# Six slots for raw weights, and plain fp32 values on 32-column tiles in the first attention of a decoder kernel

## The chip, the cores and the metric

One Trainium2 chip, all 8 of its cores. Each core runs the same program: two cores share one of four sequences, and both do its layer 0 whole. The time is device microseconds of the slowest core; a change is judged by the median of its runs.

## What is computed

A post-norm decoder of two layers on x [4, 256, 512] with a context of 64 rows; each layer is self attention, cross attention and a feed-forward with experts, each followed by a layer norm. The change touches layer 0's self attention:

```python
q = (x @ wq_w.T + wq_b).reshape(b, t, 32, 16)
k1 = (x @ wk_w.T + wk_b); v1 = (x @ wv_w.T + wv_b)          # one head of 16 for all 32
scores = jnp.where(causal, jnp.einsum('bqhd,bkd->bhqk', q, k1) / jnp.sqrt(16.), -jnp.inf)
weights = jax.nn.softmax(scores, axis=-1)
attn = jnp.einsum('bhqk,bkd->bqhd', weights, v1).reshape(b, t, 512)
return attn @ wo_w.T + wo_b
x = _layernorm(x + that)
```

## The kernel before

Products keep fp32 accuracy by splitting: an operand is rounded to fp32r (`high`, ScalarE or VectorE), the rest is subtracted (`low`, VectorE or GpSimd), and `products` (L46 to 55) makes three matmuls: high x high, high x low, low x high. All engines run their own lists, ordered by hand, and meet in semaphores.

**Weights** (`Stream`, L67 to 187). SP loads batches of 1 MB, four chunks each, in the order of `weight_batches`: 0 `a0_q`, 1 `a0_o`, 2 `x0_q0`, 3 `x0_q1`, 4 `x0_k0`, 5 `x0_k1`, 6 `x0_v0`, 7 `x0_v1`, 8 `x0_o0`, 9 `x0_q2`, 10 `x0_o1`, 11 `x0_q3` and so on in pairs. Batch b goes to slot b % RAW; before its load SP waits until batch b - RAW is free: a batch that is split is free when its low parts are made (L121, 122), another when TensorE has used it (L125). The first RAW batches go out at the start, ahead of `a0_bo`, `x` and the constants. In the self attention, `a0_o` and `x0_q0` are split one chunk every second unit, from unit 5 on (`beside`); `x0_q1` after all units, by ScalarE and GpSimd.

**Self attention** (`l0_self_attention`). The queries are four chunks of 128 rows (8 heads). A chunk has six units: v = 0, 1 are four heads each of the first 128 tokens (one tile of keys), v = 2 to 5 two heads each of the last 128 (two tiles of keys). The chain of a unit: `scores` (TensorE, bank SB[u % 3]), `maxima` (VectorE), the exponential with its sum (ScalarE, L455, into `pb`), `reciprocal` (VectorE), the scaling `pb` (GpSimd, L387), four transposes into TB[u % 2] (TensorE, L617), `pth` (ScalarE, L445) and `ptl` (VectorE, L519) out of that bank, and `attend` (TensorE). Iteration u of each engine has scores of u, transposes of u - 4 and attend of u - 6 on TensorE; `pth` of u - 5 and the exponential of u on ScalarE; on VectorE the reciprocal of u - 1, `ptl` of u - 5 and the maximum of u + 1.

The values are stored in four strips of 32 stationary columns (`vdh`, `vdl`: 16 columns of values for even heads' rows, 16 for odd ones, zeros between). `attend` multiplies all 128 columns with up to 512 moving ones at once, 3 or 6 matmuls a unit, and of the result OB[qt] only each head's own strip is used. `strip_parts` picks these: `oh` (ScalarE, L477) and `ol` (VectorE, L535) are four instructions of 32x128 each, in iterations u with (u - 7) % 6 in (1, 5).

The query of the next chunk (`query`, 12 matmuls) is made in iteration u % 6 = 1, with `query_high` on ScalarE and `query_low` on VectorE in the same iteration, and `stack` (4 matmuls) in iterations 3 and 5, its copy `qs` on ScalarE in 4 and 5. After the units come `project` (the output product) in parts, and `finish`, its last.

**Boundary.** TensorE's cross attention (`tensor`, after L803) starts with `context(0)` (the context's keys: batches 4, 5, `wait_raw`), `before.finish`, `context(1)` (its values: batches 6, 7), the transposes of the normalised rows of tiles 0 and 1 (L239), and the first query. `context` is plain fp32 on two halves of the array, 64 stationary columns each. VectorE runs `boundary`: output, moments, normalise of tile 0, output and moments of tile 1, low of tile 0, normalise and low of tile 1. GpSimd has the lows of `x0_q1`, then `krs`, then the inverse roots.

Of the kernel before, what the change touches and what calls it, by code (L numbers as in the profile page):

```python
# [22 lines left out]
P = 128  # L23
# [45 lines left out]
class Stream:  # L69
# [4 lines left out]
    CHUNKS, RAW, SPLIT = 4, 4, 4  # L74
# [215 lines left out]
def l0_self_attention(own, k, a):  # L290
# [5 lines left out]
    UN = 6  # L296
# [15 lines left out]
    STRIPS = 4  # L312
    v_rows = sb("v_rows", [P, NT, STRIPS * HD0])
    vdh, vdl = sb("vdh", [P, 2, 2, P], R), sb("vdl", [P, 2, 2, P], R)
# [8 lines left out]
    pth, ptl = sb("pth", [P, 2, 4, P], R), sb("ptl", [P, 2, 4, P], R)  # L323
# [3 lines left out]
    STRIP = 2 * HD0  # L327
# [3 lines left out]
    def strips(t, odd):  # L331
        return t[:, :, odd].rearrange("p k (s r) -> p k s r", r=STRIP)[:, :, :, odd * HD0:(odd + 1) * HD0]

    values = v_rows[:].rearrange("p k (s r) -> p k s r", r=HD0)

    def strip_parts(qt, c):
        for i in range(STRIPS):
            rows = slice(i * STRIP, (i + 1) * STRIP)
            yield OB[qt][rows, i * P:(i + 1) * P], rows, slice(qt * P, (qt + 1) * P)
# [79 lines left out]

    def scalar(act):  # L420
        act.wait_ge(m.kv_in, 16)
        nc.scalar.activation(kvh[:], kvraw, ACT.Copy).then_inc(m.kv_hi, 1)
        for kts, arrived in zip(halves(), x_in):
# [10 lines left out]
        stack_out(act, 0, 0)  # L434
        act.wait_ge(m.vt_ready, 1)
        nc.scalar.activation(v_rows[:], OB[0][:, 0:NT * P].rearrange("p (t n) -> p t n", t=NT)[:, :, STACK:],
                             ACT.Copy).then_inc(m.vt_out, 1)
        stack_out(act, 0, 1)
        for u in range(UB + 8):
            if 5 <= u < UB + 5:  # L440
                i = u - 5
                act.wait_ge(m.t_ready, i + 1)
                if i >= 2:
                    act.wait_ge(m.o_ready, i - 1)
                nc.scalar.activation(pth[:, i % 2], TB[i % 2][:].rearrange("p (n q) -> p n q", q=P),  # L445
                                     ACT.Copy).then_inc(m.t_hi, 1)
# [18 lines left out]
            if u == 1:  # L465
                act.wait_ge(m.vt_out, 1)
                act.wait_ge(m.zeroed, 1)
                for odd in range(2):
                    last = nc.scalar.activation(strips(vdh, odd), values, ACT.Copy)
                last.then_inc(m.vd_hi, 1)  # L470
# [16 lines left out]
    def vector(dve):  # L487
# [22 lines left out]
        for u in range(UB + 8):  # L510
            if 1 <= u < UB + 1:
# [4 lines left out]
            if 5 <= u < UB + 5:  # L516
                i = u - 5
                dve.wait_ge(m.t_hi, i + 1)
                nc.vector.tensor_tensor(ptl[:, i % 2], TB[i % 2][:].rearrange("p (n q) -> p n q", q=P),  # L519
                                        f32(pth[:, i % 2]), ALU.subtract).then_inc(m.t_lo, 1)  # L520

            if u + 1 < UB:
                maxima(dve, u + 1)
            if u < UB and u % UN == 1 and u // UN + 1 < NCH:
                query_low(dve, u // UN + 1)
            if u == 2:
                dve.wait_ge(m.vd_hi, 1)
                for odd in range(2):
                    last = nc.vector.tensor_tensor(strips(vdl, odd), values, f32(strips(vdh, odd)), ALU.subtract)
                last.then_inc(m.vd_lo, 1)  # L530
# [26 lines left out]
    def tensor(pe):  # L557
# [1289 lines left out]
def build(nc, a, out):  # L1847
    with ExitStack() as ctx:
# [228 lines left out]
```

## Time and profile before

| | us |
|---|---|
| median of 3 runs | 555.79 (555.24 to 568.59) |
| the profiled execution | 554.44 |
| its span on the slowest core, 7 | 552.6 (others from 546.1) |

Times in rows are microseconds from the start of that span, means of one instruction are ns. PE is TensorE's matmul, PEld its weight load, DVE VectorE, ACT ScalarE, POOL GpSimd, SP the queue that issues the loads. L54 is `products`. A row's start is exact; the ends of matmuls are modelled, so the distance of two starts tells more of TensorE than a duration.

### The profile page before, as it was taken

What the parts mean: (1) busy time and instruction counts of PE and PEld (TensorE: products, weight loads), DVE (VectorE), ACT (ScalarE), POOL (GpSimd) and SP (SyncE); (2) the same over time, 40 slices, a digit from 0 to 9 for tenths busy, and PEclk for the clock granted to TensorE, in tenths of its full rate; (3) what the DMA queues carried; (4) which work ended last, traced back from release to release, by engine and by line L of the source; (5) the groups of instructions that cost most, each with busy time, mean ns of one, the idle gap of its engine ahead of it and who ended that gap; (6) DMA issues with size and microseconds to landing.
All of it is one profiled execution on the core that took longest, in us unless ns stands there. A gap on an engine that the chain in (4) does not pass through costs nothing.

```text
span 552.6 us, 8403 instructions; the slowest of 8 cores (546.1 to 552.6 us)
## 1 busy us (share of the span) xinstructions
PE 477.2 (86%) x2910; PEld 404.5 (73%) x2910; DVE 288.3 (52%) x643; ACT 305.7 (55%) x834; POOL 316.3 (57%) x282
## 2 busy tenths in 40 slices
PE   2788786699999996757999899999878999999964
PEld 1677673277777774535999799999756999999853
DVE  2378865236555556475256764645636254454533
ACT  2599973156555555132368577677641285666730
POOL 2176754026555559174059687786862076666862
PEclk9989999799999999785999999999989999999987
DMA  7951020714444445311104234324350056444100
GB/s 197 312 154 65 14 77 9 312 59 161 157 170 158 166 163 206 116 34 49 72 1 152 94 138 153 123 107 153 103 200 2 1 168 267 177 154 154 75 0 20
DMA packets 12825, 67.59 MB, mean 122 GB/s; under 512 B 2672, under 2 KB 3184, under 8 KB 5232
## 3 DMA queue, kind: packets, MB, share of 16 engines
q1 hardware_dynamic: 12784, 67.06, 34.3%
q8 instruction: 23, 0.38, 0.2%
q14 instruction: 18, 0.15, 0.1%
HBM read 66.80 MB, written 0.26 MB: 121 GB/s over the span
## 4 chain that ended last, share of the span: by engine, by line
PE 68%; DVE 11%; ACT 8%; POOL 5%; issue 4%; DMA 2%; SPq 1%; POOLq 0%; ACTq 0%; DVEq 0%
PE bank L54 44%; PE bank L1738 5%; POOL w_low L164 4%; PE bank L803 2%; PE bank L793 2%; PE bank L1760 2%; ACT a_pb L455 2%; ACT w_high L150 2%; DMA w_raw<-in_a_wq 1%; DVE a_ol L1416 1%; PE bank L832 1%; PE bank L617 1%; PE bank L264 1%; PE bank L258 1%; DMA w_raw<-in_x_wv 1%
## 5 line engine op out<-in xcount | busy, mean ns | idle before, releaser
L164 POOL TENSOR_TENSOR w_low<-w_raw,w_high 128x512 fp32r<-128x512 f32 x159 | 203.6, 1302 | 53.6 <-ACT w_high L150 53.5
L150 ACT ACTIVATE w_high<-w_raw 128x512 fp32r<-128x512 f32 x152 | 87.2, 632 | 5.3 <-DMA w_raw<-in_a_wq 5.2
L54 PE MATMUL bank<-xT_high,w_high 128*128 128x256 f32 (+1 forms) x176 | 51.4, 292 | 4.3 <-DVE w_low L167 4.2
L54 PE MATMUL bank<-xT_low,w_high 128*128 128x256 f32 (+1 forms) x176 | 50.9, 289 | 0.0
L54 PE MATMUL bank<-xT_high,w_low 128*128 128x256 f32 (+1 forms) x176 | 50.8, 289 | 0.0
L1288 POOL TENSOR_TENSOR a_pb<-a_pb,a_rinv 128x512 f32<-128x512 f32 (+1 forms) x32 | 25.8, 827 | 43.1 <-DVE a_rinv L1403 43.0
L1592 POOL TENSOR_TENSOR x_pb<-x_pb,x_rinv 128x640 f32<-128x640 f32 x16 | 20.1, 1253 | 37.5 <-DVE x_rinv L1701 37.5
L1341 ACT ACTIVATE a_pb<-bank,a_nmax 128x256 f32<-128x256 f32 x64 | 26.5, 419 | 25.8 <-DVE a_nmax L1395 24.6
L54 PEld LDWEIGHTS bank<-xT_high,w_high 128*128 128x128 f32 x176 | 34.3, 195 | 5.1 <-DVE w_low L167 4.5
L387 POOL TENSOR_TENSOR a_pb<-a_pb,a_rinv 128x512 f32<-128x512 f32 x24 | 25.0, 1040 | 20.1 <-DVE a_rinv L515 20.0
L54 PE MATMUL bank<-w_high,a_oh 128*128 128x512 f32 x72 | 30.2, 420 | 5.0 <-DVE a_ol L1417 5.0
L54 PEld LDWEIGHTS bank<-xT_low,w_high 128*128 128x128 f32 x176 | 34.3, 195 | 0.2
L54 PEld LDWEIGHTS bank<-xT_high,w_low 128*128 128x128 f32 x176 | 34.3, 195 | 0.0
L1738 PE MATMUL bank<-x_xT,w_raw 128*128 128x128 f32 x256 | 31.0, 275 | 0.0
L1738 PEld LDWEIGHTS bank<-x_xT,w_raw 128*128 128x128 f32 x256 | 30.3, 192 | 0.0
L455 ACT ACTIVATE a_pb<-bank,a_nmax 128x128 f32<-128x128 f32 (+1 forms) x64 | 26.3, 424 | 5.0 <-DVE a_nmax L484 4.6
L54 PE MATMUL bank<-w_low,a_oh 128*128 128x512 f32 x72 | 28.8, 401 | 0.0
L54 PE MATMUL bank<-w_high,a_ol 128*128 128x512 f32 x72 | 28.7, 399 | 0.0
L54 PE MATMUL bank<-w_high,xT_high 128*128 128x512 f32 (+1 forms) x68 | 28.4, 418 | 0.0
L935 DVE TENSOR_REDUCE x_qv<-x_q 128x4 f32<-128x512 f32 x16 | 10.6, 663 | 32.9 <-ACT x_q L860 32.9
L232 POOL TENSOR_TENSOR n_rs<-n_ve,minus_half 128x1 f32<-128x1 f32 x10 | 5.5, 548 | 38.1 <-DVE n_ve L214 38.1
L54 PE MATMUL bank<-w_high,xT_low 128*128 128x512 f32 (+1 forms) x68 | 26.9, 395 | 0.0
(287 smaller groups left out, 1403.3 us busy)
## 6 DMA issues: line engine op xcount, KB each, us to landing
w_raw<-in_x_wq SPq DMA_DIRECT2D x16, 1024.0 KB, 5.2
w_raw<-in_x_wo SPq DMA_DIRECT2D x16, 1024.0 KB, 5.5
w_raw<-in_a_wo SPq DMA_DIRECT2D x9, 1024.0 KB, 4.9
w_raw<-in_a_wq SPq DMA_DIRECT2D x8, 1024.0 KB, 5.2
w_raw<-in_x_wk SPq DMA_DIRECT2D x3, 1024.0 KB, 4.9
w_raw<-in_x_wv SPq DMA_DIRECT2D x3, 1024.0 KB, 4.9
w_raw<-in_f_w SPq DMA_DIRECT2D x2, 1024.0 KB, 4.8
w_raw<-in_a_wk SPq DMA_DIRECT2D x1, 1024.0 KB, 4.9
```

Source lines behind the costliest of these rows:

```text
L54: last = nc.tensor.matmul(out, lhsT, rhs, start=start and i == 0, stop=stop and i == len(passes) - 1, skip_group_check=cover)
L150: self.nc.scalar.activation(self.high[:, slot, c], raw, ACT.Copy).then_inc(self.m.high_act, 1)
L164: self.nc.gpsimd.tensor_tensor(self.low[:, slot, c], raw, f32(self.high[:, slot, c]), ALU.subtract).then_inc(self.m.low_pool, 1)
L387: nc.gpsimd.tensor_tensor(pv, pv, rinv[:, u % PBUF, 0:n].unsqueeze(2).to_broadcast([P, n, wd]), ALU.mult).then_inc(m.p_done, 1)
L455: last = nc.scalar.activation(pv[:, i], SB[u % 3][:, i * wd:(i + 1) * wd], ACT.Exp, bias=nmax[:, u % PBUF, i:i + 1], accum_out=rsum[:, u % ...
L793: last = nc.tensor.matmul(SB[:, at:at + CTX], qT[:, h, t * P:(t + 1) * P], kT[:, u % QUARTER, u // QUARTER], start=True, stop=True)
L803: last = nc.tensor.matmul(UB[i][half_rows(j), :], vT[:, u % QUARTER, u // QUARTER], w.raw_chunk(f"x0_o{u}", 2 * i + j), start=True, stop=True)
L1288: last = nc.gpsimd.tensor_tensor(pv, pv, rinv[:, p % 2, :, q:q + 1].to_broadcast([P, 2, S - q * P]), ALU.mult)
L1341: last = nc.scalar.activation(pb[:, p % 2, j, q, q * P:], score(j, q), ACT.Exp, bias=nmax[:, p % 2, j, q:q + 1], accum_out=rsum[:, p % 2, ...
L1592: nc.gpsimd.tensor_tensor(pb[:, p % 2], pb[:, p % 2], rinv[:, p % 2].unsqueeze(2).to_broadcast([P, 2, KEYS]), ALU.mult).then_inc(m.p_done, 1)
L1738: last = nc.tensor.matmul(QB[p % 2][:, h * P:(h + 1) * P], weights[:, kt * HD:(kt + 1) * HD], xT[:, kt], start=kt == 0, stop=kt == KT - 1)
L1760: last = nc.tensor.transpose(bank, pb[:, p % 2, j, at:at + n], k.ident[:])
```

## The change

The ring of raw weights gets six slots; `x0`'s context tiles move into memory that layer 1 reuses. In the self attention the values are kept once, in plain fp32 (`vd`, 32 columns for even heads and 32 for odd ones), and the transposed probabilities are copied once (`pt`), by ScalarE for every third unit and by VectorE for the others. `attend` makes four plain fp32 matmuls of 32 stationary by 128 moving columns, each on the strip of the array whose output rows are the head pair's, so OB[qt] is 128x128 and `oh`, `ol` are one instruction each. On VectorE the copy comes first, then the maximum of u + 1, then the reciprocal of u - 1; `query_low` moves from u % 6 = 1 to 2 and `ol` one iteration later.

```diff
-    CHUNKS, RAW, SPLIT = 4, 4, 4
+    CHUNKS, RAW, SPLIT = 4, 6, 4
...
-        for t in (kd, pick_h, pick_l, vdh, vdl):
+        for t in (kd, pick_h, pick_l, vd):
...
+    def by_act(u):
+        return u % 3 == 0
+    def copied(pe, u):
+        on_act = sum(by_act(i) for i in range(u + 1))
+        if on_act:
+            pe.wait_ge(m.out_act, on_act)
+        if u + 1 - on_act:
+            pe.wait_ge(m.out_dve, u + 1 - on_act)
...
-        nc.scalar.activation(v_rows[:], OB[0][:, 0:NT * P].rearrange("p (t n) -> p t n", t=NT)[:, :, STACK:],
-                             ACT.Copy).then_inc(m.vt_out, 1)
+        for odd in range(2):
+            last = nc.scalar.activation(vd[:, :, odd, odd * HD0:(odd + 1) * HD0],
+                                        OB[0][:, 0:NT * P].rearrange("p (t n) -> p t n", t=NT)[:, :, STACK:STACK + HD0],
+                                        ACT.Copy)
+        last.then_inc(m.vd_out, 1)
...
-            if 5 <= u < UB + 5:
+            if 5 <= u < UB + 5 and by_act(u - 5):
...
-                nc.scalar.activation(pth[:, i % 2], TB[i % 2][:].rearrange("p (n q) -> p n q", q=P),
-                                     ACT.Copy).then_inc(m.t_hi, 1)
+                nc.scalar.activation(pt[:, i % 2], TB[i % 2][:].rearrange("p (n q) -> p n q", q=P),
+                                     ACT.Copy).then_inc(m.out_act, 1)
...
-                for bank, rows, cols_ in strip_parts(qt, c):
-                    last = nc.scalar.activation(oh[rows, c, cols_], bank, ACT.Copy)
-                last.then_inc(m.o_hi, 1)
+                nc.scalar.activation(oh[:, c, qt * P:(qt + 1) * P], OB[qt][:, 0:P], ACT.Copy).then_inc(m.o_hi, 1)
...
+            if 5 <= u < UB + 5 and not by_act(u - 5):
+                i = u - 5
+                dve.wait_ge(m.t_ready, i + 1)
+                if i >= 2:
+                    dve.wait_ge(m.o_ready, i - 1)
+                nc.vector.tensor_copy(pt[:, i % 2], TB[i % 2][:].rearrange("p (n q) -> p n q", q=P)).then_inc(
+                    m.out_dve, 1)
+            if u + 1 < UB:
+                maxima(dve, u + 1)
             if 1 <= u < UB + 1:
...
-            if u < UB and u % UN == 1 and u // UN + 1 < NCH:
+            if u < UB and u % UN == 2 and u // UN + 1 < NCH:
                 query_low(dve, u // UN + 1)
...
-            if u >= 7 and (u - 7) % UN in (1, UN - 1):
-                c, qt = (u - 7) // UN, (u - 7) % UN // 4
+            if u >= 8 and (u - 8) % UN in (1, UN - 1):
+                c, qt = (u - 8) // UN, (u - 8) % UN // 4
...
-            pe.wait_ge(m.t_lo, u + 1)
+            copied(pe, u)
...
-                last = products(nc, out, [(vdh[:, kt, odd], vdl[:, kt, odd], pth[:, u % 2, kt::kts],
-                                           ptl[:, u % 2, kt::kts])], start=v in (0, 2) and kt == 0,
-                                stop=v in (1, UN - 1) and kt == kts - 1, cover=True)
+                for i in range(n):
+                    odd, strip = divmod(j + i, STRIPS)
+                    last = nc.tensor.matmul(OB[qt][strip * STRIP:(strip + 1) * STRIP, 0:P], vd[:, kt, odd],
+                                            pt[:, u % 2, i * kts + kt], start=odd == 0 and kt == 0,
+                                            stop=odd == 1 and kt == kts - 1, skip_group_check=True)
```

## Rows read from the trace of the kernel before

**Rows 1.** The head of the page.

```profile
span 552.6 us, 8403 instructions; the slowest of 8 cores (546.1 to 552.6 us)
...
PE 477.2 (86%) x2910; PEld 404.5 (73%) x2910; DVE 288.3 (52%) x643; ACT 305.7 (55%) x834; POOL 316.3 (57%) x282
```

**Rows 2.** Busy time by stretch: length, engines' busy us, granted clock, DMA share, GB/s.

```profile
19.87:36.96 17.09, 13.75 (x66) 11.98 (x67) 9.51 (x23) 13.25 (x52) 9.23 (x9) 0.90 0.77 196
36.96:51.10 14.14, 12.48 (x90) 11.04 (x89) 10.68 (x26) 12.74 (x48) 10.30 (x10) 1.00 0.18 70
...
75.40:87.09 11.69, 11.22 (x69) 9.44 (x68) 6.21 (x15) 5.47 (x17) 4.22 (x3) 1.00 0.01 1
87.09:108.64 21.55, 11.31 (x44) 4.08 (x44) 7.74 (x18) 5.05 (x11) 6.99 (x7) 0.76 0.44 168
```

**Rows 3.** The chain that ended last: start, us, what.

```profile
89.04 4.96 POOL w_low L164 x4
94.02 5.86 DMA w_raw<-in_x_wv
100.01 5.78 PE bank L741 x16
...
121.67 1.87 PE bank L803 x8
...
442.28 1.78 PE bank L1738 x16
```

**Rows 4.** Timeline of TensorE in the loop: start, us, instruction.

```profile
45.77 0.63 PE L617 MATMUL bank<-ident,a_pb 128*128 128x128 f32 x4
46.16 0.37 PE L54 MATMUL bank<-a_pth,a_vdh 128*128 128x256 f32 x1
...
46.95 0.28 PE L581 MATMUL bank<-a_qh,a_pick_h 128*128 128x256 f32 x1
...
47.42 0.40 PE L605 MATMUL bank<-a_caus,ident_r 128*128 128x512 f32 x1
47.65 0.41 PE L608 MATMUL bank<-a_kd,a_qs 128*128 128x256 f32 x2
47.90 0.60 PE L617 MATMUL bank<-ident,a_pb 128*128 128x128 f32 x4
...
51.10 0.28 PE L54 MATMUL bank<-xT_high,w_high 128*128 128x256 f32 x1
...
52.52 0.28 PE L605 MATMUL bank<-a_caus,ident_r 128*128 128x256 f32 x1
```

**Rows 5.** Groups by form, 20 to 88: count, busy us, mean ns, idle before.

```profile
L519 DVE TENSOR_TENSOR a_ptl<-bank,a_pth 128x512 fp32r<-128x512 f32 x24 | 16.3, 680 | 4.5 <-ACT a_pth L445 4.2
...
L445 ACT ACTIVATE a_pth<-bank 128x512 fp32r<-128x512 f32 x24 | 14.6, 607 | 4.6 <-PE bank L54 4.4
...
L477 ACT ACTIVATE a_oh<-bank 32x128 fp32r<-32x128 f32 x31 | 8.2, 265 | 2.1 <-PE bank L54 1.8
L535 DVE TENSOR_TENSOR a_ol<-bank,a_oh 32x128 fp32r<-32x128 f32 x28 | 8.0, 287 | 3.1 <-ACT a_oh L477 2.5
```

**Rows 6.** Who waited for whom, whole span: us in total, times, longest.

```profile
PE bank L741 <- DMA w_raw<-in_x_wv: 8.4, 1, 8.4
```

**Rows 7.** Timeline of SP, which issues the loads.

```profile
35.57 16.34 SPq L130 DMA_DIRECT2D w_raw<-in_x_wk  x2
```

**Rows 8.** Timelines of the boundary on TensorE and VectorE.

```profile
87.09 3.65 PE L741 MATMUL bank<-w_raw,ctx_raw 128*64 128x512 f32 x16
90.67 0.50 PE L54 MATMUL bank<-w_high,a_oh 128*128 128x512 f32 x1
...
95.53 0.55 DVE L218 TENSOR_SCALAR acc<-acc,n_mv,n_rs 128x512 f32<-128x512 f32 x1 [0.87 <-POOL n_rs L232]
...
107.03 0.69 DVE L225 TENSOR_TENSOR xT_low<-bank,xT_high 128x512 fp32r<-128x512 f32 x1 [9.22 <-ACT xT_high L246]
...
108.64 0.48 PE L54 MATMUL bank<-w_high,xT_high 128*128 128x512 f32 x1
```

More of the change, by code:

```diff
@@ L311, in l0_self_attention @@
     kfs, kd = sb("kfs", [STACK, S], R), sb("kd", [P, 2, S], R)
-    STRIPS = 4
-    v_rows = sb("v_rows", [P, NT, STRIPS * HD0])
-    vdh, vdl = sb("vdh", [P, 2, 2, P], R), sb("vdl", [P, 2, 2, P], R)
+    STRIP = 2 * HD0
+    STRIPS = P // STRIP
+    vd = sb("vd", [P, NT, 2, STRIP])
     qh, ql = sb("qh", [P, S], R), sb("ql", [P, S], R)
@@ L326, in l0_self_attention @@
     YB = (SB[0], SB[1])
-    STRIP = 2 * HD0
     HALF = KT // 2
     bias_kv, scale_kv, sign_k, low_k = (cols[:, NCH + i:NCH + i + 1] for i in range(4))
[L331 to L339, printed above, removed]
     m = semaphores(k, "a0", "cst cst2 kv_in x_in0 x_in1 kv_hi kv_lo x_hi x_lo kv_made kv_done kf_hi kd_done "
-                   "vt_ready vt_out cst_split zeroed picks vd_hi vd_lo q_ready q_hi q_lo st_ready st_out s_ready "
-                   "max_done exp_done inv_done p_done t_ready t_hi t_lo o_ready o_hi o_lo y_ready y_done bias_done")
+                   "vt_ready vd_out cst_split zeroed picks q_ready q_hi q_lo st_ready st_out s_ready "
+                   "max_done exp_done inv_done p_done t_ready out_act out_dve o_ready o_hi o_lo y_ready y_done bias_done")
     x_in = (m.x_in0, m.x_in1)
@@ L464, in scalar @@
                     stack_out(act, c, u % UN - 4)
[L465 to L470, printed above, removed]
             if u in (2, 3):
@@ L515, in vector @@
                 nc.vector.reciprocal(rinv[:, i % PBUF, 0:n], rsum[:, i % PBUF, 0:n]).then_inc(m.inv_done, 1)
[L516 to L523, printed above, removed]
-            if u < UB and u % UN == 1 and u // UN + 1 < NCH:
-                query_low(dve, u // UN + 1)
[L526 to L530, printed above, removed]
-            if u >= 7 and (u - 7) % UN in (1, UN - 1):
-                c, qt = (u - 7) // UN, (u - 7) % UN // 4
+            if u < UB and u % UN == 2 and u // UN + 1 < NCH:
+                query_low(dve, u // UN + 1)
+            if u >= 8 and (u - 8) % UN in (1, UN - 1):
+                c, qt = (u - 8) // UN, (u - 8) % UN // 4
                 dve.wait_ge(m.o_hi, c * 2 + qt + 1)
-                for bank, rows, cols_ in strip_parts(qt, c):
-                    last = nc.vector.tensor_tensor(ol[rows, c, cols_], bank, f32(oh[rows, c, cols_]), ALU.subtract)
-                last.then_inc(m.o_lo, 1)
+                tok = slice(qt * P, (qt + 1) * P)
+                nc.vector.tensor_tensor(ol[:, c, tok], OB[qt][:, 0:P], f32(oh[:, c, tok]), ALU.subtract).then_inc(
+                    m.o_lo, 1)
             if u + 2 in beside:
@@ L614, in transpose @@
             if u >= 2:
-                pe.wait_ge(m.t_lo, u - 1)
+                copied(pe, u - 2)
             for i in range(4):
@@ L1883, in build @@
                 n1 = Norm(ctx, k, "n1", k.acc, NT, k.ps[0:2])
-                with ExitStack() as own:
-                    a0, n1.rows_done = l0_self_attention(own, k, a)
                 second_sems = counted(late)
@@ L1888, in build @@
                 n3 = Norm(ctx, k, "n3", k.acc, NT, (k.ps[5], k.ps[1]))
+                context_tiles = l0_context_tiles(early, nc)
+                k.sems, k.taken = early, first_sems
+                with ExitStack() as own:
+                    a0, n1.rows_done = l0_self_attention(own, k, a)
+                k.sems, k.taken = late, second_sems
                 with ExitStack() as own:
```

8 lines of the change are left out of this document (3 added, 5 removed).

## The prediction, made before the change was timed

> **What bounds the kernel now.** First the head of the page [rows 1]: TensorE is busy 86% of a 552.6 us span, no other engine over 57% (the 73% beside it is its own weight load). That is an average over stages, so the next view is the stages side by side [rows 2]. The L0 self attention's loop over 24 units runs from 19.87 to about 75. In its second chunk of six units, 36.96 to 51.10 (14.14 us), ScalarE is busy 12.74, TensorE 12.48 (with modelled ends, so too high), GpSimd 10.30. A tail of 11.69 us follows. Then comes the boundary to the cross attention, 87.09 to 108.64, where TensorE works 11.31 of 21.55 us at a mean clock of 0.76. The chain that ended last shows why [rows 3]: 4.96 us of GpSimd's `w_low`, 5.86 us of a transfer of `x_wv`, then `context(1)` (L741).
>
> In the loop I read TensorE's starts, since its matmuls overlap [rows 4]: four transposes 0.39 (45.77 to 46.16), an attend 0.79 (to 46.95), four stack products 0.47, scores with v < 2 0.48, twelve query products 1.42 (51.10 to 52.52). The scores with v >= 2 are one product of 256 and one of 512 columns, 0.12 (half of the 0.23 from 47.42 to 47.65) and 0.23. A chunk is 6 x 0.79 + 6 x 0.39 + 2 x 0.48 + 4 x 0.35 + 1.42 + 2 x 0.47 = 11.8 us. So ScalarE's 12.74 is the floor of the 14.14, TensorE is 0.9 under it, and the rest is waits.
>
> **The ring (RAW 4 to 6).** SP issues loads in order, and a batch waits for the one RAW places before it. Batch 7, `x0_v1`, waits today for the low parts of batch 3, `x0_q1`; GpSimd ends them at 94.00 and the transfer lands at 99.9 [rows 3]. It is the one weight transfer that TensorE waits for, 8.4 us [rows 6]. With six slots it waits for batch 1, `a0_o`, which is split in units 5 to 11. Today `x0_k1` waits for exactly that, and its issue ends at 35.57 + 16.34 = 51.9 [rows 7], so `x0_v1` lands some 30 us before its use.
>
> What is late next in that place? Count from E, the end of the last attend (87.09). TensorE: `context(0)` 3.6, `finish` 0.8 [rows 8], then `context(1)` at the pitch of `context(0)`, 3.6 instead of 5.78: E + 8.0. GpSimd: ScalarE has one `oh` of 0.3 where four strips took 1.1 (4 x 0.265 [rows 5]), so `x0_q1`'s lows start at E + 1.1 and end at E + 6.1. With 1.6 for the two roots behind them (93.95 to 95.53, where normalise starts, [rows 8]) and 0.55 for normalise, tile 0 is ready at E + 8.2. Its transposes and `xT_high` end at E + 9.5. VectorE meanwhile does output and moments of tile 1, 1.8 us, to E + 10.0, and then `xT_low`. From the start of `xT_low` to the first query product are 108.64 - 107.03 = 1.6 [rows 8]: E + 11.6, against today's E + 21.5. **Gain 9.9.** The two batches added at the start lie behind the weights that the first units need, and ahead of `a0_bo`, `x` and the constants, for which nobody waits before 75. In the cross attention no engine waits for a weight transfer ([rows 6] is the only such wait), so the depth buys nothing there.
>
> **The loop.** ScalarE's copies `pt` are 2 a chunk instead of 6 (4 x 0.50 less by starts; mean 0.61 [rows 5]), and `oh` is one 128-column instruction instead of four: I take 0.3, as a strip of 32x128 has the same 128 columns and takes 0.265. ScalarE: 12.74 - 2.0 - 1.6 = 9.1. VectorE loses six `ptl` and gets four `pt`. A plain copy out of PSUM on VectorE is in no row. The nearest are ScalarE's copy of the same bank, 0.61, and VectorE's subtraction out of it, 0.68 [rows 5]; I take 0.65. With `ol` one instruction for four: 10.68 - 4.1 + 2.6 - 2 x 0.85 = 7.5. GpSimd keeps 10.3.
>
> TensorE: an attend becomes four plain fp32 matmuls with 32 stationary and 128 moving columns, eight records in the trace, since each such matmul shows as two. Full width with 128 columns, L1738, 16 records take 1.78, 0.111 each [rows 3]: with no overlap an attend is 0.89. With 64 stationary and 512 moving columns, on two halves in turn, 16 records of L741 take 3.58 (87.09 to 90.67 [rows 8]) and 8 of L803 1.87 [rows 3]. So one record costs (3.58 - 1.87) / 8 = 0.214 and going in and out 0.16. At full width 512 columns would be 4 x 0.111 = 0.444, so neighbouring halves overlap in pairs. A matmul's own two records share a strip, so pairs are what I expect of 32 columns too: 8 x 0.111 / 2 + 0.16 = **0.61**. The ends are four strips at once, 0.22 + 0.16 = 0.38, and none, 0.89 + 0.16 = 1.05.
> The Trainium skill (TensorEngine Tiling (Array Packing), Key Properties) says that a change of the tiling mode drains the TensorE; that speaks against an attend which stands 24 times between full-width work. The 0.16 above is what the trace shows of it.
>
> TensorE's chunk is then 11.8 - 6 x 0.18 = 10.7, the new floor, over GpSimd's 10.3. Two waits are added. `ol` of a chunk's second half is made an iteration later (u - 8), behind the maximum of the unit whose scores TensorE has just issued, and the attend of v = 2 waits for it: about 0.25 until the scores' own end (a product of 512 columns lasts 0.40 where the next starts after 0.23 [rows 4]) and the semaphore, 0.7 for the maximum, which reads as much as `ptl`, 0.1 for the reciprocal, 0.3 for `ol` and 0.1, less 0.39 of transposes: 1.0 a chunk. `query_low` moves to u % 6 = 2, behind the next unit's maximum, and `stack` waits for it: 0.25 + 0.7 + 0.1 + 0.5 less transposes and attend (1.0), 0.5 a chunk. With 0.3 of other waits the chunk is 12.5, 1.6 less than 14.14. The reciprocal, now behind the maximum, costs nothing: its product is transposed three iterations later. If that cover were gone it would be up to 0.7 a unit, 17 us.
> From the second chunk to 75.40 are 38.4 us, 2.7 chunks: 2.7 x 1.6 = 4.4. The first seven units (17.09 us, ScalarE 13.25 busy [rows 2]) lose `vdh`, `vdl` and two or three ScalarE copies: 1.2. The tail is TensorE end to end (11.22 of 11.69 [rows 2]) with six attends: 6 x 0.18 = 1.1. **Gain 6.7.**
>
> **Sum.** 9.9 + 6.7 = 16.6. The profiled execution took 554.44 with a span of 552.6; so span 536.0, execution 537.8, and against the median of 555.79 (1.35 above the profiled one) **539 us**, 3.0% faster. What follows is the same work, shifted.
>
> **Rivals.**
> 1. *No overlap on the strips.* Attend 1.05: chunk 11.8 + 1.6 + 1.0 of waits, over 14.1, so the loop gains nothing; start 1.0, tail loses 1.6, boundary 9.9: 9.3 in all, 546.5. For it: no row shows 32 columns. Against: L803's pairs [rows 3]. 0.15.
> 2. *Four strips at once.* Attend 0.38, TensorE's chunk 9.3, GpSimd's 10.3 the floor, 11.2 with waits: 2.7 x 2.9 + 1.2 + 6 x 0.41 + 9.9 = 21.4, 534.4. Against: a chunk's four units with v >= 2 have two strips each. 0.14. The Trainium skill (TensorEngine Tiling (Array Packing), Theoretical Speedup) allows 4x for 32 columns, which would be this case.
> 3. *Another wait takes the transfer's place.* If GpSimd's split and roots, or another load, were as late as the transfer is, only the 0.8 of `oh` is left of the 9.9: 7.5, 548.3. Against: GpSimd is done at E + 7.7 by its own durations. 0.08.
> 4. *TensorE's clock falls in the loop: slower than before.* In the first stretch, where TensorE's records cover 13.75 of 17.09 us, the clock is 0.90 [rows 2]. The new waits leave TensorE idle 1.8 of 12.5 us. At 1.2 GHz a chunk is 2 x 10.7 + 1.8 = 23.2, 10.7 more; the gain of 16.6 is gone once 1.6 chunks run so, and with all 2.7 and the tail it is 539 + 29 + 10 = 578. Against: today TensorE has work 11.8 of 14.14 us, a smaller share, at a clock of 1.00. 0.03.
>
> **Numbers.** My case has the remaining 0.60. The range is 532 (rival 2, and 2.4 for a cheaper start) to 547.5 (just past rival 1). Two per cent, about what a measurement of this kernel can tell from no change, ends at 544.7. Faster: 0.60 + 0.14, and 0.04 as part of rivals 1 and 3 lies below 544.7 when the other terms come out well: 0.78. Same: 0.19. Slower: 0.03.
>
> **What would show it.** L741 waits for no transfer, `x_wv` is issued before 75, and from the last attend to the first query product are 11.6 us at a clock near 1. In the loop attends take 0.61 from start to start, chunks 12.5, ScalarE is busy near 75% and TensorE waits for `ol` in the third iteration of a chunk. From the first query product to the end it is 444.0 us (552.6 - 108.64), as before. I am wrong if attends take 0.8 or more, if the chunk stays near 14, if the clock in the loop is below 1.00, or if what follows 108.64 grows.

## The result: 544.4 us, 2.2% faster

The median went from 555.99 to 544.41 us, 11.6 less: ratio 0.9776, 95% interval 0.9755 to 0.9797. It lies inside the predicted range of 532 to 547.5, and 5.4 us over the predicted 539. In two of the five runs of the changed kernel, at 580 us, the cores of one die had a lower clock; the ratio leaves them out, and the median of the other three is 543.89. The profiled execution took 543.89 us, 10.55 less than the one of before. Its head:

```profile
span 542.1 us, 8485 instructions; the slowest of 8 cores (533.5 to 542.1 us)
PE 477.4 (88%) x2982; PEld 397.7 (73%) x2982; DVE 275.9 (51%) x609; ACT 290.3 (54%) x793; POOL 315.9 (58%) x281
```

TensorE works 477 us as before [rows 1]; what went is idle time. The busy time by stretch, columns as in [rows 2] (first seven units, second chunk, rest of the loop, tail from the first output product, boundary):

```profile
19.72:37.09 17.37, 14.31 (x76) 11.74 (x76) 7.87 (x19) 12.32 (x51) 7.39 (x7) 1.00 0.90 270
37.09:51.14 14.05, 12.00 (x111) 8.94 (x107) 9.28 (x22) 9.97 (x41) 10.96 (x11) 1.00 0.46 133
51.14:74.15 23.01, 19.55 (x176) 13.92 (x175) 14.98 (x38) 16.21 (x65) 17.74 (x17) 1.00 0.18 59
74.15:83.21 9.06, 9.04 (x75) 6.42 (x77) 2.47 (x5) 0.77 (x2) 4.11 (x3) 1.00 0.22 89
83.21:95.45 12.24, 9.12 (x43) 3.36 (x44) 6.97 (x15) 4.15 (x8) 7.09 (x7) 1.00 0.32 90
```

The boundary shrank from 21.55 to 12.3 us (`context(0)` starts at 83.14, 0.07 ahead of the last row). The chunk of six units did not: 14.05 against 14.14, though ScalarE does 9.97 in it instead of 12.74. The 14.14 of [rows 2] starts at 36.96, 0.23 ahead of the first query product at 37.19; from query product to query product the chunk was 13.91 and is 13.98.

The 1.00 of the first row is no reading of the clock. By its starts TensorE ran at 1.2 GHz, the lower of its two levels, up to 31: 256 columns take 0.21 (29.36 to 29.58), and from 33.2 on 0.12. Before the change it did so up to 25.8 and again from 33 to 36.

To compare kernels I cut every core's span at starts that all of them have and took the median of the eight cores. The segments, in us: the first query product of chunk 2 to that of chunk 3 ("chunk"); on to the first output projection ("last"); on to `context(0)` ("tail"); on to the first query product of the cross attention ("boundary"); on to `xT_high` of the next norm ("cross 1"); on to the first query product of the second half ("middle"); on to the issue of the output ("end").

| kernel | chunk | last | tail | boundary | cross 1 | middle | end |
|---|---|---|---|---|---|---|---|
| before | 13.91 | 25.87 | 10.13 | 21.46 | 122.58 | 206.13 | 112.43 |
| after | 13.97 | 23.01 | 9.06 | 12.33 | 124.11 | 206.83 | 112.77 |
| e1 ring alone, five slots | 13.90 | 25.86 | 10.10 | 12.42 | 124.34 | 207.53 | 113.23 |
| e2 loop alone, four slots | 13.96 | 23.00 | 9.06 | 20.69 | 123.02 | 206.24 | 113.27 |
| e3 `ol`, `query_low` early | 13.40 | 21.38 | 9.03 | 12.32 | 124.12 | 206.81 | 112.63 |
| e4 rounding on ScalarE | 12.41 | 21.44 | 9.06 | 12.32 | 122.83 | 207.02 | 112.67 |
| e5 reciprocal first | 13.09 | 21.94 | 9.07 | 12.68 | 124.04 | 207.01 | 112.76 |
| e6 edits of e3 and e4 | 11.90 | 20.21 | 9.04 | 12.32 | 124.11 | 207.04 | 113.13 |
| e7 e6, attends in pairs | 12.10 | 19.05 | 8.44 | 12.41 | 124.34 | 205.18 | 113.17 |
| e8 e6, attends cut in two | 13.50 | 21.73 | 9.72 | 12.68 | 124.59 | 206.11 | 113.19 |
| e9 e6, reciprocal first | 11.78 | 20.10 | 9.04 | 12.32 | 124.11 | 207.00 | 111.89 |
| e10 e7, reciprocal first | 11.96 | 19.06 | 8.45 | 12.58 | 124.24 | 205.85 | 113.08 |
| e11 e10 and 12 products | 11.97 | 19.05 | 8.44 | 12.40 | 122.60 | 206.04 | 112.71 |
| e12 after and 12 products | 13.96 | 23.02 | 9.06 | 12.32 | 123.00 | 206.97 | 113.98 |

The account of the change: boundary 9.1, last part 2.9, tail 1.1, chunk nothing: 13.1 gained. Later 1.5 + 0.7 + 0.3 = 2.5 are given back. The part ahead of chunk 2 differs by 0.1; it runs from 29 to 38 us between the cores of any kernel here.

The new instructions of the loop, groups by form, columns as in [rows 5]:

```profile
L625 PE MATMUL bank<-a_pt,a_vd 128*32 128x128 f32 x192 | 12.9, 280 | 1.4 <-DVE a_ol L528 1.4
L513 DVE COPY a_pt<-bank 128x512 f32<-128x512 f32 x16 | 10.9, 680 | 6.3 <-PE bank L625 6.3
...
L475 ACT ACTIVATE a_oh<-bank 128x128 fp32r<-128x128 f32 x8 | 2.3, 285 | 5.1 <-PE bank L625 5.1
```

The copy on VectorE costs 0.68 (0.65 predicted), `oh` 0.285 (0.3). TensorE's timeline in the second chunk, against [rows 4]:

```profile
38.98 0.60 PE L610 MATMUL bank<-ident,a_pb 128*128 128x128 f32 x4
39.51 0.63 PE L625 MATMUL bank<-a_pt,a_vd 128*32 128x128 f32 x8
40.07 0.39 PE L598 MATMUL bank<-a_caus,ident_r 128*128 128x256 f32 x1
40.29 0.39 PE L601 MATMUL bank<-a_kd,a_qs 128*128 128x512 f32 x1
...
41.92 0.39 PE L574 MATMUL bank<-a_qh,a_pick_h 128*128 128x256 f32 x1 [0.24 <-DVE a_ql L397]
...
45.96 0.63 PE L610 MATMUL bank<-ident,a_pb 128*128 128x128 f32 x4 [1.40 <-DVE a_pt L513]
...
48.66 0.43 PE L625 MATMUL bank<-a_pt,a_vd 128*32 128x128 f32 x8
49.01 0.51 PE L598 MATMUL bank<-a_caus,ident_r 128*128 128x512 f32 x1
...
50.16 0.63 PE L610 MATMUL bank<-ident,a_pb 128*128 128x128 f32 x4 [0.41 <-DVE a_pt L513]
...
54.24 0.63 PE L625 MATMUL bank<-a_pt,a_vd 128*32 128x128 f32 x8 [0.70 <-DVE a_ol L528]
```

The kernel before, behind the four transposes at 47.90 [rows 4]:

```profile
48.25 0.48 PE L54 MATMUL bank<-a_pth,a_vdh 128*128 128x512 f32 x1
48.57 0.40 PE L54 MATMUL bank<-a_ptl,a_vdh 128*128 128x512 f32 x1
```

An attend with v >= 2 takes 0.56 from start to start (39.51 to 40.07), one with v < 2 0.35 (48.66 to 49.01). But the four transposes ahead of it now take 0.53 (38.98 to 39.51) instead of 0.35 or 0.36 (before, 47.90 to 48.25; the 0.39 that the prediction read at 45.77 stands behind a short wait), and the first product behind it 0.22 instead of 0.12, or 0.35 instead of 0.23 where it has 512 columns. With these neighbours an attend costs 0.84 for v >= 2 and 0.63 for v < 2, 0.77 in the mean, and it was 0.79.

A part of this need not be the narrow tiles: before the change the first product behind the transposes also took 0.32 (48.25 to 48.57) where one of 512 columns takes 0.23, at full width throughout. So the 0.10 behind the attend may be the step from plain fp32 to fp32r, which no run here separates. The 0.17 ahead of it has no such step.

And a wait of 1.40 us for VectorE's copy is there that no step had named. The marked waits of the chunk are 0.24, 1.40 and 0.41. By starts they are more, as the ends of matmuls are modelled: the transposes at 45.96 come 1.80 behind the product ahead of them, where 0.24 is usual. All waits by starts are 2.5 us; TensorE's own 11.5 (e6, below) and these make the 13.97. The timelines of VectorE and GpSimd at that place:

```profile
43.92 1.30 DVE L152 CAST w_high<-w_raw 128x512 fp32r<-128x512 f32 x1
45.14 0.68 DVE L513 COPY a_pt<-bank 128x512 f32<-128x512 f32 x1
...
43.90 1.04 POOL L376 TENSOR_TENSOR a_pb<-a_pb,a_rinv 128x512 f32<-128x512 f32 x1
```

VectorE's rounding of a quarter of `w_high` takes 1.30 us where it starts 0.02 behind GpSimd's scaling. At 39.87 and 49.01 the same instruction takes 0.40 and 0.41. TensorE waits for the copy behind it.

The boundary, in the chain that ended last (start, us, what):

```profile
83.21 3.61 PE bank L734 x16
86.84 0.61 ACT x_ksq L883
87.47 0.70 DVE x_kss L939
88.22 0.81 issue
89.03 0.69 DVE acc L538
...
90.93 0.55 POOL n_rs L232
...
94.44 0.56 DVE acc L218
95.04 0.66 PE bank L239 x4
```

No transfer and no `w_low` is in it. SP's timeline has the issue of `x_wv` at 37.6:

```profile
37.59 15.81 SPq L130 DMA_DIRECT2D w_raw<-in_x_wv  x2
```

### The profile page after: what moved, and what is told of

It is laid out like the page before. It is cut to its first block, busy times and chain, and to the rows that moved or that the text cites. A ratio compares the mean times of both kernels' runs of the same rounds, so it can differ in the third digit from the quotient of the medians.

```text
span 542.1 us, 8485 instructions; the slowest of 8 cores (533.5 to 542.1 us)
## 1 busy us (share of the span) xinstructions
PE 477.4 (88%) x2982; PEld 397.7 (73%) x2982; DVE 275.9 (51%) x609; ACT 290.3 (54%) x793; POOL 315.9 (58%) x281
## 4 chain that ended last, share of the span: by engine, by line
PE 71%; DVE 12%; ACT 5%; POOL 5%; issue 4%; DMA 1%; SPq 1%; POOLq 0%; ACTq 0%; DVEq 0%
PE bank L54 44%; PE bank L1731 5%; POOL w_low L164 3%; PE bank L796 2%; PE bank L786 2%; PE bank L1753 2%; PE bank L625 2%; DMA w_raw<-in_a_wq 1%; DVE a_ol L1409 1%; ACT w_high L150 1%; PE bank L610 1%; PE bank L258 1%; PE bank L825 1%; PE bank L264 1%; PE bank L259 1%
## 5 line engine op out<-in xcount | busy, mean ns | idle before, releaser
L1281 POOL TENSOR_TENSOR a_pb<-a_pb,a_rinv 128x512 f32<-128x512 f32 (+1 forms) x32 | 25.8, 827 | 43.2 <-DVE a_rinv L1396 43.0
L460 ACT ACTIVATE a_pb<-bank,a_nmax 128x128 f32<-128x128 f32 (+1 forms) x64 | 26.3, 423 | 11.3 <-DVE a_nmax L481 11.1
L481 DVE TENSOR_REDUCE a_nmax<-bank 128x2 f32<-128x512 f32 (+1 forms) x24 | 16.5, 687 | 23.9 <-PE bank L601 23.9
L246 ACT ACTIVATE xT_high<-bank 128x512 fp32r<-128x512 f32 x9 | 5.4, 598 | 41.5 <-PE bank L239 41.5
```

The source lines that it names most:

```text
L460: last = nc.scalar.activation(pv[:, i], SB[u % 3][:, i * wd:(i + 1) * wd], ACT.Exp, bias=nmax[:, u % PBUF, i:i + 1], accum_out=rsum[:, u % ...
L481: nc.vector.tensor_reduce(nmax[:, u % PBUF, 0:n], SB[u % 3][:].rearrange("p (n w) -> p n w", n=n), AX.X, ALU.max, negate=True).then_inc(m. ...
L1281: last = nc.gpsimd.tensor_tensor(pv, pv, rinv[:, p % 2, :, q:q + 1].to_broadcast([P, 2, S - q * P]), ALU.mult)
```

## The experiments

**The two halves alone.** e1 is the kernel before with the context tiles allocated where the change puts them and five slots (six don't fit beside its `pth` and `ptl`).

```diff
-    CHUNKS, RAW, SPLIT = 4, 4, 4
+    CHUNKS, RAW, SPLIT = 4, 5, 4
...
```

> The kernel before with five slots in the ring, and the context tiles where the change puts them (six slots don't fit beside the old value tiles). x0_v1 then waits for the low parts of x0_q0, made in the loop. Theory A (the boundary's gain is the transfer's alone, and has nothing to do with the loop): last attend to first query 12.5 to 13 us where before has 21.5, the loop unchanged (13.9 a chunk), 547 us. Rival (another wait takes its place unless the loop changes too): 552 or more.

549.64 us, ratio 0.987 (0.9836 to 0.9904), between the 547 of the theory and the 552 of the rival. The boundary is the theory's, 12.42 instead of 21.46, and the loop untouched. The gain of 9.0 there is 7.2 in the whole; cross 1 grows by 1.8 and the middle by 1.4. Five slots do in the boundary what six do.

e2 is the changed kernel with four slots (`RAW` 6 to 4).

> The change without its ring: four slots. Theory A: only the loop's last part (2.9 us), the tail (1.0) and the shorter copy of the context ahead of the split (0.8) are gained, 551.5 us, and the boundary keeps its wait for x0_wv. If the 1.5 us that the changed kernel loses in the cross attention come from the ring's earlier transfers, they are absent here and present with the ring alone; if they come from where the clock falls by chance, they are in some cores of either.

551.72 us, ratio 0.9916 (0.9884 to 0.9949). The loop is the changed kernel's to 0.01 us, and the boundary is back at 20.69. By their ratios the halves gain 7.2 and 4.7 us, 11.9 together; both at once gain 12.5. Within their intervals, some 1.9 us each for the halves, they add up. TensorE's clock in the first 8 us of cross 1 is 1.00 on seven of eight cores in e2 and on three in e1: the growth of cross 1 comes with the shorter boundary (more below).

**Why the chunk stood still.** e3 puts `query_low` and `ol` of the changed kernel back where they were.

```diff
-            if u < UB and u % UN == 2 and u // UN + 1 < NCH:
+            if u < UB and u % UN == 1 and u // UN + 1 < NCH:
...
-            if u >= 8 and (u - 8) % UN in (1, UN - 1):
-                c, qt = (u - 8) // UN, (u - 8) % UN // 4
+            if u >= 7 and (u - 7) % UN in (1, UN - 1):
+                c, qt = (u - 7) // UN, (u - 7) % UN // 4
```

> The changed kernel with query_low back at u % 6 = 1 and ol back at iteration u - 7 on VectorE. Theory B (the loop's chunk stayed at 14.0 because of new waits on VectorE's order): TensorE's waits for ol (0.70) and for ql (0.24) are gone, 0.9 us a chunk, 542 us. Rival C (the chunk stayed because every attend on 32-column tiles costs TensorE a change of mode in and out, so that TensorE is the floor): its share of waits is small and comes back elsewhere, 544.

541.66 us, ratio 0.9724 (0.9689 to 0.9758). Chunk 0.6 less, last part 1.6 less. The later `ol` and `query_low` cost, as predicted. The chunk shows less than the 1.5 foretold, as the wait for `ol` is not in it: the attends of this chunk are those of the first one, which wait for no `ol`. It stands at 54.24 and 67.56, 0.70 each, in the last part. Roundings are still stretched here, to 1.11 and 1.24.

e4 leaves the order and moves the roundings of `a0_o` and `x0_q0` from VectorE to ScalarE, which has room now.

```diff
-        return ("high_dve" if name in ("a0_o", "x0_q0") else "high_act",
-                "low_pool")
+        return "high_act", "low_pool"
...
+            if u + 2 in beside:
+                w.split_high(act, *beside[u + 2])
...
-            if u + 2 in beside:
-                w.split_high(dve, *beside[u + 2], "high_dve")
```

> The changed kernel with the roundings of a0_o and x0_q0 made by ScalarE, in the same iterations, in place of VectorE. ScalarE is busy 9.97 of 14.05 us a chunk, so 3 x 0.55 more fit. Theory B: the rounding of 1.3 us that lies beside a GpSimd scaling, and TensorE's wait of 1.40 behind it, go away: 1.4 a chunk in two chunks and some more at the start, 541 us. Rival C: 544, as TensorE is the floor.

539.92 us, ratio 0.9692 (0.9655 to 0.9729). Chunk and last part each lose 1.6, the size of the 1.40 wait; it was the rounding. This is the largest single term of the loop, and it isn't in the diff.

e5 leaves the rounding on VectorE and puts the reciprocal ahead of the next maximum again.

```diff
-            if u + 1 < UB:
-                maxima(dve, u + 1)
             if 1 <= u < UB + 1:
...
+            if u + 1 < UB:
+                maxima(dve, u + 1)
```

> The changed kernel with the reciprocal of u - 1 ahead of the maximum of u + 1 on VectorE, as before the change. My prediction's price for this part is nothing: 544 us, chunk and last part within 0.3 us. Rival: the maxima taken ahead are what lets ScalarE run without waiting; then its waits for maxima (11.1 us over the loop) grow and the loop is 2 us or more longer.

541.44 us, ratio 0.9757 (0.9718 to 0.9796): chunk 0.9 less, last part 1.1. That is neither the nothing of the prediction nor the rival's longer loop. The timelines of VectorE and GpSimd show why:

```profile
42.72 0.42 DVE L152 CAST w_high<-w_raw 128x512 fp32r<-128x512 f32 x1
43.05 0.69 DVE L513 COPY a_pt<-bank 128x512 f32<-128x512 f32 x1
...
41.53 1.04 POOL L376 TENSOR_TENSOR a_pb<-a_pb,a_rinv 128x512 f32<-128x512 f32 x1
43.89 1.04 POOL L376 TENSOR_TENSOR a_pb<-a_pb,a_rinv 128x512 f32<-128x512 f32 x1 [1.32 <-DVE a_rinv L519]
```

The reciprocal releases GpSimd's scaling. Taken early, the scaling ends (42.57) before the rounding starts, which then takes 0.42. Behind the maximum, it falls on the rounding. The place of one 0.15 us instruction decides whether the two meet, and gives back 0.9 of e4's 1.6 in the chunk.

**TensorE's own time, and the change of mode.** e6 has both the edits of e3 and e4.

> The changed kernel with both: VectorE's old places for query_low and ol, and the roundings on ScalarE. Theory B and C together: VectorE's waits go, and TensorE's own 11.9 us a chunk by starts are left as the floor: chunk 12.0 where each alone gave 13.40 and 12.41, last part below 21.4, 539 us or a little less. If only waits mattered (C wrong), the chunk would go to 11 or below.

538.65 us, ratio 0.9696 (0.9668 to 0.9725). Its second chunk on the slowest core (columns as in [rows 2]), and two rows of it:

```profile
37.56:49.50 11.94, 11.87 (x111) 8.98 (x107) 7.42 (x18) 10.99 (x43) 9.98 (x10) 1.00 0.49 146
```

```profile
44.34 0.39 PE L600 MATMUL bank<-a_kd,a_qs 128*128 128x512 f32 x1
44.72 0.63 PE L609 MATMUL bank<-ident,a_pb 128*128 128x128 f32 x4
```

By modelled ends TensorE covers all of it. By starts it waits for VectorE's copy twice more: the transposes at 44.72 come 0.38 behind the product ahead of them and those at 48.59 come 0.47 behind, where 0.24 is usual, and each then takes 0.03 longer. Without this 0.4 TensorE's own time for a chunk is 11.5, against 10.7 in the prediction. Read the same way it was 11.6 before the change. By the ratio e6 is no better than e4: its loop is 1.7 us shorter, but cross 1 is 124.11 where e4 has 122.83. That is the clock in the first 8 us of cross 1, 1.00 on five of eight cores in e4 and on none in e6.

e8 is e6 with each attend cut into two halves, one ahead of the transposes and one behind: the same products, one more change of mode in and out for each unit.

```diff
+            if u >= 6:
+                attend(u - 6, (0,))
...
             if u >= 6:
-                attend(u - 6)
+                attend(u - 6, (1,))
```

> The kernel e6_both with each attend cut in two halves of two matmuls, one ahead of the transposes and one behind. Same matmuls, one more change of mode per unit. Theory C: 24 x 0.25 = 6 us longer than e6_both where TensorE is the floor. Rival (a change costs nothing to speak of): the same time.

545.29 us, ratio 0.9817 (0.9789 to 0.9846). The chunk grows by 1.60 us. TensorE's timeline:

```profile
45.40 0.39 PE L600 MATMUL bank<-a_kd,a_qs 128*128 128x512 f32 x1
45.72 0.41 PE L626 MATMUL bank<-a_pt,a_vd 128*32 128x128 f32 x4
46.06 0.66 PE L609 MATMUL bank<-ident,a_pb 128*128 128x128 f32 x4
46.65 0.41 PE L626 MATMUL bank<-a_pt,a_vd 128*32 128x128 f32 x4
46.99 0.38 PE L573 MATMUL bank<-a_qh,a_pick_h 128*128 128x256 f32 x1
```

With v >= 2 an added change costs 0.27: the product ahead takes 0.32 (45.40 to 45.72) instead of 0.24, the transposes 0.59 (46.06 to 46.65) instead of 0.53, and the two halves 0.34 each where the whole attend took 0.56. With v < 2 it costs 0.48, but there the halves also go on two strips at a time where the whole one had four. This sums to 2.0 a chunk; the 0.4 of waits in e6 goes, which leaves the 1.6. The Trainium skill (TensorEngine Tiling (Array Packing), Key Properties) says that a change of the tiling mode drains the TensorE. These runs agree; a visit more costs 0.27 us.

e7 is e6 with two attends together in every second iteration, which needs four `pt` buffers and leaves room for five slots.

```diff
...
-            if u >= 6:
+            if u >= 7 and u % 2:
+                attend(u - 7)
                 attend(u - 6)
```

> The kernel e6_both with the attends of two units one behind the other in every second iteration, four buffers for pt (five slots in the ring, for the memory). Half as many changes of the tiling mode. Theory C (a change in and out costs 0.25 us: transposes 0.39 to 0.53, first product of the scores 0.12 to 0.22): 12 x 0.25 = 3 us less work for TensorE, loop and time up to 3 us shorter than e6_both. Rival: the 0.56 of an attend are its own matmuls, and pairing saves nothing.

538.58 us, ratio 0.969 (0.9645 to 0.9735): e6's time, where up to 3 us less were foretold. The last part loses 1.16 and the tail 0.60. The chunk doesn't shrink: 12.10, now with waits for the copies.

```profile
47.46 0.63 PE L609 MATMUL bank<-ident,a_pb 128*128 128x128 f32 x4 [0.48 <-DVE a_pt L514]
48.01 0.65 PE L624 MATMUL bank<-a_pt,a_vd 128*32 128x128 f32 x16
48.59 0.39 PE L54 MATMUL bank<-xT_high,w_high 128*128 128x256 f32 x1
```

A pair takes 0.57 to 0.59 (48.01 to 48.59), where two attends alone take 1.12 (v >= 2) or 0.71. So e7 changes two things: it halves the visits, and it puts the matmuls of two units with v >= 2 on four strips. By starts TensorE's own time in the chunk falls from 11.5 to 9.7, 1.2 of it in the attends and 0.6 at their neighbours. The other 2.4 of the chunk are waits.

One estimate fits all these attends: 0.22 for each matmul that a strip has to do (two records at the 0.111 of [rows 3]), strips side by side, and 0.13 once a visit. That makes 0.35 for one matmul a strip (measured 0.34 and 0.35) and 0.57 for two (0.56 to 0.59).

**Is the order worth anything once the rounding is off VectorE?** e9 is e6, e10 is e7, each with the edit of e5.

> The kernel with both the earlier order of ol and query_low and the two roundings on ScalarE, and in it the reciprocal put back ahead of the next unit's maximum. Theory: what the order 'maximum first' cost in the changed kernel was a wait of TensorE for the copies of pt, since it put GpSimd's scaling on top of VectorE's rounding. Here the rounding is on ScalarE and TensorE works 11.90 us a chunk without a wait, so the order is worth nothing more: chunk 11.9, ratio as before, near 0.969. Rival: the order costs in itself, through the reciprocal that GpSimd waits for, wherever the rounding is made: then the chunk stays 11.9 but its last part and tail fall by 1 to 2 us, 537.

538.11 us, ratio 0.9666 (0.9644 to 0.9688). Chunk 11.78 against 11.90, last part 20.10 against 20.21. The rival's 1 to 2 us are not there: the order cost through the rounding.

> The kernel with attends in pairs, and in it the reciprocal put back ahead of the maximum. In the pairs kernel TensorE's own work fell to some 11.1 us a chunk (each pair saves one change of mode in and out), but the chunk stayed 12.10, with waits of 0.74 and 0.47 for VectorE's copies of pt. Theory: these waits stand behind VectorE's maximum and GpSimd's scaling out of step, and go with the earlier reciprocal: chunk 11.4, the loop 1 to 2 us shorter, 537. Rival: the copies of pt are late because VectorE has too much in front of them in any order: chunk 12.1, 538.6 again.

538.18 us, ratio 0.9659 (0.9636 to 0.9681). The theory fell: chunk 11.96, not 11.4, and TensorE still waits 0.35 to 0.67 in it. (TensorE's own time is 9.7, not the 11.1 of the expectation.) The rival, VectorE's copies late in any order, fits. Its trace shows what makes them late, here on VectorE and TensorE:

```profile
43.28 0.69 DVE L482 TENSOR_REDUCE a_nmax<-bank 128x2 f32<-128x512 f32 x1 [0.29 <-PE bank L600]
43.89 0.68 DVE L514 COPY a_pt<-bank 128x512 f32<-128x512 f32 x1
...
44.72 0.63 PE L609 MATMUL bank<-ident,a_pb 128*128 128x128 f32 x4 [0.67 <-DVE a_pt L514]
```

The copy stands behind a maximum that itself waits for the scores of 42.85, so 1.3 us of VectorE lie between these scores and the transposes at 44.72. TensorE has only 0.8 of work in between where no attend stands there (43.08 to 43.89). No run moves the copy ahead of that maximum in the pairs kernel.

**Where 1.5 us of cross 1 went.** e11 is e10 with 12 products of 512 columns in the boundary, into a bank that nobody reads.

```diff
+        def busy(n):
+            for _ in range(n):
+                nc.tensor.matmul(TB[:], k.ident_r[:], w.parts("x0_q0", 0)[0], start=True, stop=True)
...
         context(pe, 1)
+        busy(3)
         norm.transpose(pe, 0)
+        busy(9)
         norm.transpose(pe, 1)
```

> The pairs kernel with the reciprocal first, and 12 matmuls of 512 columns added in the boundary, 3 ahead of the transposes of the first tile and 9 between the two tiles' transposes, into a bank that nobody reads; they add work and change no result. Theory: the changed kernel gives about 1 us back in the cross attention because TensorE's granted clock is 0.79 in the first 8 us after the first query product on most cores, where TensorE was idle just before; with the added products the clock is 1.00 there on all cores, and the stretch from the first query product to xT_high of the second half is at most 123.0 us instead of 124.1: about 1 us under the kernel without them. Rival: the stretch grew for another reason: clock 1.00 but the stretch still 124, or the products delay the transposes and the boundary grows by up to 1 us.

535.58 us, ratio 0.9618 (0.9594 to 0.9642): by the medians 2.6 us faster than e10 with more work in it, though the two intervals touch. Cross 1, where the clock is read, has 1.64 of it. Windows of the 8 us ahead of the first query product and of the 8 us behind it, in the changed kernel (core 1), in e10 (core 7) and in e11 (core 4). After the length come TensorE's busy time and so on; the granted clock is the third column from the end.

```profile
87.00:94.95 7.95, 4.83 (x26) 1.90 (x25) 6.52 (x13) 1.20 (x2) 3.70 (x5) 1.00 0.53 162
94.95:102.95 8.00, 8.00 (x35) 6.36 (x33) 1.98 (x3) 2.75 (x5) 0.00 (x0) 0.79 0.98 328
```

```profile
81.89:89.89 8.00, 4.80 (x24) 2.05 (x21) 6.22 (x13) 1.19 (x2) 3.40 (x5) 0.88 0.59 179
89.89:97.89 8.00, 8.00 (x31) 6.48 (x30) 1.82 (x3) 2.75 (x5) 0.00 (x0) 0.70 0.96 302
```

```profile
78.90:86.90 8.00, 7.80 (x37) 3.96 (x37) 6.58 (x13) 1.19 (x2) 3.76 (x5) 1.00 0.62 210
86.90:94.90 8.00, 7.31 (x40) 5.82 (x39) 2.08 (x4) 3.83 (x7) 0.00 (x0) 1.00 0.99 303
```

Where TensorE worked 4.8 of the 8 us ahead, the clock behind is 0.79 or 0.70, a mean in which part of the stretch ran at 1.2 GHz; where it worked 7.8, it is 1.00. In e11 it is 1.00 on all eight cores, and cross 1 is 122.5 to 123.0 on each; in e10 it is 1.00 on three cores, those with 122.6 to 122.8. The fall is not on every core: in the changed kernel cores 0 and 3 have 1.00 behind the same boundary, and cross 1 of 122.7 and 123.0. What decides among cores with the same 4.8 us of work is not shown. Before the change it was 1.00 on six of eight cores; there the clock had been low up to and in `context(1)` (5.78 us, [rows 3]) and was at 1.00 again in the last 4 us ahead of the query product on five cores and at 0.93 to 0.98 on the others. The Trainium skill (TensorE: Matmul & The Clock Gate, Part 1: The HAM clock gate) says that the throttled state is the default and that activity releases it. This pair of runs agrees: with more products ahead the clock stays at 1.00.

e12 adds the same 12 products to the changed kernel alone.

> The changed kernel as it is, with the 12 added matmuls of 512 columns in the boundary alone. Theory: in the changed kernel the stretch from the first query product to xT_high of the second half is 124.1 us on the median core where it was 122.6 before, because TensorE's granted clock is 0.79 in the first 8 us of it on most cores; the added products, which change no result, bring it to 1.00 on all cores and the stretch to 122.6, about 1.5 us off the changed kernel's 544.4: 543. The loop and the boundary stay at 13.97, 23.0 and 12.3. Rival: what took 2.6 us off the pairs kernel was tied to its other timing, and here the time stays within 0.5 us of the changed kernel.

The stretch did as the theory says: the clock behind the first query product is 1.00 on all eight cores, and cross 1 falls from 124.11 to 123.00. The time does not settle it: 545.17 us, ratio 0.9728 (0.9665 to 0.979), which overlaps the changed kernel's 0.9776. On two cores the clock fell later in cross 1, which took 126.7 and 127.1 there at mean clocks of 0.93 and 0.92, and the kernel before was at 557.95 in the same series. Whether the rival holds for the whole time stays open.

## Why the prediction was right or wrong

- **Ring and transfer: right.** TensorE waits for no `x_wv`; its issue starts at 37.6. Boundary gain 9.9 predicted, 9.1 measured over the cores.
- **The boundary's own steps: 0.7 short.** `context(1)` took 3.65 and GpSimd's lows ran from E + 1.0 to E + 6.0, both as foretold (E is 83.14). The first query product came at E + 12.3 instead of E + 11.6. The step that missed is "1.6 for the two roots behind them": by the chain, tile 0 hung on VectorE, which had `x_kss` (0.70) and the work behind it (0.81) to do before the output of tile 0 at 89.03. GpSimd waited 0.70 for it, and normalise started at E + 8.4 instead of E + 7.6.
- **Attend 0.61: mis-sized, the main miss.** Its own starts are under it: (4 x 0.56 + 2 x 0.35) / 6 = 0.49, with pairs of strips at once for v >= 2 as foretold and 0.13 in the place of the 0.16. What the sum left out is what the neighbours pay, 0.17 ahead and 0.11 behind. In the chunk, 11.6 - 6 x 0.79 = 6.9 are the rest of TensorE's work as before the change; of 11.5 now that leaves (11.5 - 6.9) / 6 = 0.77 an attend, all but the old one. The 0.16 came from blocks of halves (`context(0)` and L803), and what a block costs the work around it isn't in their rows.
- **So TensorE's chunk 10.7: wrong, 11.5.** It was 11.6 before, not 11.8. The tail gained the 1.1 foretold (1.07), by luck: two attends stand side by side there, in 0.59 us (80.99 to 81.58) where they took 1.48, which is 0.9 of it and was no term of the sum. ScalarE came to 9.97 (9.1) and VectorE to 9.28 (7.5), the 1.30 us rounding included; neither is the floor.
- **The waits.** `ol` 1.0 foretold, 0.70 measured, and not in this chunk; `ql` 0.5, measured 0.24 (0.31 by starts). Not foretold: 1.40 for `a_pt`. The step that failed is "The reciprocal, now behind the maximum, costs nothing"; its cover, three iterations, held for the transposes, but the step followed only the product and not the engine that makes it. GpSimd's scaling came later and met VectorE's rounding. e4, without that rounding on VectorE, gives 1.6 back in a chunk, e5 with the reciprocal alone 0.9.
- **Loop gain 6.7: measured 4.0.** Of the 4.4 for 2.7 chunks (0.2 of each chunk's 1.6 was the early start of the 14.14) 2.9 came, all from the last, where four waits for `a_ptl` (2.01, 1.62, 0.39 and 0.26) gave way to 0.41 and 0.70. The start's 1.2 did not show, and why is open: the transfers took a share of 0.90 there instead of 0.77, and TensorE ran at the lower clock up to 31.
- **"What follows is the same work, shifted": wrong by 2.5 us.** 1.5 is TensorE's clock behind the boundary, shown by e10 and e11; in the changed kernel itself e12 gives 1.1 of it back. The other 1.0, in the middle and the end, was not settled; those segments vary by as much among the variants.
- **Rivals.** No overlap on the strips: refuted, eight records in 0.35 and 0.56 where 0.89 was the rival's. Four strips at once: true of v < 2, and of pairs in e7, but the floor was not GpSimd. Another wait in the transfer's place: it cost 0.7. The clock fell, but not in the loop: behind the boundary.

The sum again, for the profiled execution: 537.8 predicted + 0.8 (boundary) + 2.7 (loop) + 2.5 (behind it) = 543.8, against 543.89.

## What to carry to other kernels

Price a narrow-tile matmul with its neighbours: here the attends saved a third of their own time and their neighbours gave nearly all of it back, so put such matmuls side by side, and on as many strips as there are. When an instruction is moved, follow what it releases to the engine that then starts, and look whether that engine and VectorE get in each other's way; here one rounding of 0.4 us turned to 1.3. After an idle stretch, look at the granted clock of the work behind it: filling 3 us of idle TensorE (7.80 busy of 8 instead of 4.80) took 1.6 us off the stretch behind it in e11 and 1.1 in e12. In the whole time it shows in e11, 2.6 us by the medians, and not surely in e12. The best version (e11) runs at 0.962 of the kernel before. And where ends are modelled, compare starts: a chunk that looked covered still had 0.4 us of waits.

## What the runs showed of the hardware that was not expected

- An fp32 to fp32r rounding of 128x512 on VectorE takes 0.42 us, and 1.11 to 1.30 when it starts 0.02 to 0.31 behind a GpSimd product or subtraction of two tiles in SBUF. It ends 0.28 behind GpSimd's end (45.22 against 44.94), so it waits for the whole instruction. Where it starts ahead, GpSimd's takes longer instead (1.13 at 40.03, beside the rounding of 39.87). Either can come first when they start together: with the scaling at 53.99 and the rounding at 54.01 the rounding takes 0.42 and the scaling 1.33 instead of 1.04, on each of the eight cores. The Trainium skill (SBUF — State Buffer, SBUF: two separate sides) says that the ports which both use are held exclusively for an instruction; the 1.30 agrees. VectorE's copies out of PSUM, 0.68, keep their length beside GpSimd.
- Eight records of 128x32 by 128 columns take 0.35 us on four strips and 0.56 on two, sixteen take 0.59 on four, at a full clock; a full-width record takes 0.111 [rows 3].
- Four transposes take 0.36 us ahead of a full-width product, 0.53 ahead of 32-column matmuls and 0.59 between two groups of them. A visit more to the 32-column tiles costs 0.27 us.
- The clock fell behind a boundary in which it still showed 1.00, where TensorE had worked 4.8 of the last 8 us: on six of eight cores in the changed kernel (on two of these it was already down in the last 4 us ahead), and on three in e4. Where it had worked 7.8 of 8, it fell there on none of sixteen.
